# Node-table writes in two partition groups, el copied by ScalarE, clearing shared between GpSimd and VectorE, in a graph kernel

**Profile.** How to read it: one execution, slowest core, us unless ns; L and a number is a source line. 1 busy time by engine, 2 the same in 40 slices (tenths; PEclk the granted TensorE clock), 3 DMA queues, 4 the chain that set the end, 5 groups by cost and what they waited for, 6 DMA issues and landing times.

```text
span 3826.6 us, 61909 instructions
## 1 busy us (share of the span) xinstructions
PE 2496.8 (65%) x13358; PEld 1895.8 (50%) x13358; DVE 2270.4 (59%) x8888; ACT 812.6 (21%) x2626; POOL 2589.4 (68%) x2803
## 2 busy tenths in 40 slices
PE   1888556766666666676665666666766666666665
PEld 1454334554555555354554554555355555555553
DVE  4988455555555555556555555555665555555555
ACT  0554231111111111231111111111211111111112
POOL 1466547777777777267777777776477777777772
PEclk9999787878888887787878887878878788878878
DMA  1000012222222222122222222221122222222221
GB/s 56 1 0 0 1 49 52 52 52 53 53 52 52 53 52 53 26 52 52 53 52 52 53 52 52 53 53 47 46 53 53 52 52 53 53 52 53 52 53 45
DMA packets 96706, 176.89 MB, mean 46 GB/s; under 512 B 39554, under 2 KB 56840, under 8 KB 96402
## 3 DMA queue, kind: packets, MB, share of 16 engines
q0 software_dynamic: 75264, 159.11, 16.4%
q1 hardware_dynamic: 21394, 17.29, 1.6%
HBM read 168.06 MB, written 8.19 MB: 46 GB/s over the span
## 4 chain that ended last, share of the span: by engine, by line
POOL 33%; PE 23%; DVE 15%; issue 15%; DMA 5%; DVEq 4%; POOLq 3%; ACT 1%; SPq 1%; ACTq 0%
POOL rows L417 28%; PE banks L457 23%; POOL acc L366 5%; DMA rows<-table,idx 4%; DVE prod L956 2%; DVE mov L995 2%; DVE er_e L965 2%; DVEq L946 2%; DVE acc L820 2%; DVE mov L1000 1%; POOLq L362 1%; DVE score L987 1%; DMA er_b<-in_src 1%; DVE score L988 1%; DVE hit L952 1%
## 5 line engine op out<-in xcount | busy, mean ns | idle before, releaser
L417 POOL DMA_INDIRECT rows<-table,idx x2352 | 2313.1, 983 | 750.7 <-issue 707.4
L457 PE MATMUL banks<-mov,rows 128*128 128x240 f32 x4704 | 1446.2, 468 | 1056.7 <-DVE mov L1000 1054.0
L457 PEld LDWEIGHTS banks<-mov,rows 128*128 128x128 f32 x4704 | 1084.2, 243 | 1346.6 <-ACT agg_flat L1187 1182.1
L995 DVE TENSOR_SCALAR mov<-iota,relkey 128x192 f32<-128x192 f16 x2352 | 643.7, 334 | 4.9
L457 PEld LDWEIGHTS banks<-agg_flat,wrel_sb 128*128 128x128 f32 x2784 | 466.5, 213 | 10.8 <-issue 0.9
L457 PE MATMUL banks<-agg_flat,wrel_sb 128*128 128x168 f32 x2784 | 461.6, 329 | 0.3 <-ACT agg_flat L1187 0.2
L1187 ACT ACTIVATE agg_flat<-banks 128x240 f32<-128x240 f32 x1182 | 396.7, 365 | 282.2 <-PE banks L457 276.6
L1226 ACT ACTIVATE ex<-score 128x16 f32<-128x16 f32 x588 | 127.4, 217 | 1510.1 <-DVE score L990 1510.1
L987 DVE TENSOR_TENSOR score<-rows,er_e 128x16 f32<-128x16 f32 x588 | 111.3, 189 | 536.7 <-DMA rows<-table,idx 525.3
L1000 DVE TENSOR_TENSOR mov<-hit,ex 128x192 f32<-128x192 f32 x588 | 205.1, 349 | 369.8 <-ACT ex L1226 369.8
L820 DVE TENSOR_TENSOR acc<-acc,part 128x36 f32 x1218 | 241.7, 198 | 177.9 <-ACT part L1197 22.5
(11 more groups left out here) (181 smaller groups left out, 1626.3 us busy)
## 6 DMA issues: line engine op xcount, KB each, us to landing
rows<-table,idx POOLq DMA_INDIRECT x2352, 2.5
table<-rows SPq DMA_DIRECT2D x18, 257.8 KB
x_t<-h_t SPq DMA_DIRECT2D x1, 1600.0 KB, 6.9
er_b<-x_t SPq DMA_DIRECT2D x1, 1600.0 KB, 6.8
er_b<-in_x SPq DMA_DIRECT2D x1, 1562.5 KB
out_x<-er_b SPq DMA_DIRECT2D x2, 500.0 KB
out_x<-er_b SPq DMA_DIRECT2D x1, 562.5 KB
er_b<-in_edge_weight SPq DMA_DIRECT2D x1, 390.6 KB
```

The lines of the kernel that those rows point to most:

```text
L417: pool.indirect_dma_start(rows[:, t, 0:width], None, table[:, :], bass.IndirectOffsetOnAxis(ap=idx[:, b, t:t + 1], axis=0)).then_inc(gathe ...
L457: return nc.tensor.matmul(o, a, b, start=start, stop=stop)
L995: v.tensor_scalar(mov[:, t // GT, t % GT, 0:RC], iota16[:, 0:RC], relkey[:, bass.ds(sp_no * TS + t, 1)], None, ALU.is_equal)
```

**Timings so far.**

| what | value |
|---|---|
| time, median of 3 runs | 3847.42 us (3840.92 to 3851.41) |
| the profiled execution's own time | 3828.35 us |
| its span | 3826.6 us |
| busy share of PE, DVE, ACT, POOL | 65%, 59%, 21%, 68% |
| first gather of the three layers starts at | 546.14, 1657.96, 2741.03 us |
| flag `el_wide_set`, start of its instruction | 537.59, 1650.94, 2734.18 us |

**Task.**

```python
ht = jnp.einsum('nd,rdo->nro', h, W_rel[l])
h_rel = jax.ops.segment_sum(ht[src, etype], dst, num_segments=n) + h @ W_loop[l] + b_rel[l]
z = (h @ W_gat[l]).reshape(n, H, DH)
el = jnp.sum(z * attn_l[l], axis=-1)
er = jnp.sum(z * attn_r[l], axis=-1)
e = jax.nn.leaky_relu(el[src] + er[dst], 0.2)
ex = jnp.exp(e - segment_max(e, dst)[dst])
alpha = ex / segment_sum(ex, dst)[dst]
h_gat = segment_sum(alpha[:, :, None] * z[src], dst) + b_gat[l]
hc = jnp.concatenate([h_rel, h_gat], axis=1) @ W_fuse + b_fuse
...
h = jax.nn.relu(hc)
```

**Modification.** Each table write is split into two DMAs, of partitions 0 to 111 and 112 to 124. The sync engine waits for `pair_kept` (ScalarE's copy to `rows`) and no longer for `table_rows` or for an earlier write. ScalarE copies el from PSUM to `el_all` ahead of its copy to `rows`, and VectorE's copy is gone. GpSimd clears two planes of `acc`; VectorE clears `agg_flat` and the third plane of `acc`, between its two reductions for the largest el.

```diff
--- before.py
+++ after.py
@@ -68,6 +68,7 @@
 EMPTY = 1.0e-37
 OUT_PARTS = ((0, 8), (8, 16), (16, N // P))
 EPS = 1e-5
+SPLITS = ((0, 112), (112, P))
 SLOPE = 0.2
 
 
@@ -275,13 +276,11 @@
                     sp.wait_ge(S("h_set"), CHUNKS)
                     sp.dma_start(x1_dram, h_t[:, :]).then_inc(S("x1_saved"), 16)
                 for c in range(CHUNKS):
-                    sp.wait_ge(S("table_rows"), l * CHUNKS + c + 1)
-                    if c >= 2:
-
-                        sp.wait_ge(table_written[c % 2], 16 * (l * WRITES[c % 2] + c // 2))
+                    sp.wait_ge(S("pair_kept"), (l + 1) * CHUNKS + c + 3)
                     tiles, slot = min(CT, N // P - c * CT), c * CT
-                    sp.dma_start(tables[l][c * CH:c * CH + tiles * P, :].rearrange("(k p) f -> p k f", p=P),
-                                 rows[0:P, slot:slot + tiles, :]).then_inc(table_written[c % 2], 16)
+                    for a, b in SPLITS:
+                        sp.dma_start(tables[l][c * CH:c * CH + tiles * P, :].rearrange("(k p) f -> p k f", p=P)[a:b],
+                                     rows[a:b, slot:slot + tiles, :]).then_inc(table_written[c % 2], 16)
 
                 sp.wait_ge(S("el_wide_set"), l + 1)
                 sp.nop(nofuse=True)
@@ -376,7 +375,7 @@
                     add_sums()
                 else:
                     for k in range(2):
-                        pool.wait_ge(table_written[k], 16 * WRITES[k] * stage_no)
+                        pool.wait_ge(table_written[k], 16 * len(SPLITS) * WRITES[k] * stage_no)
                     pool.wait_ge(S("el_wide_set"), stage_no)
                     pool.nop(nofuse=True)
                     pool.load(wide, el_wide[0:1, :])
@@ -444,11 +443,7 @@
                         stage_features(c, tiles, b, c + k0, h_t[:, :], "h_set", c + (stage_no * CHUNKS + 1))
                 if stage_no < L:
 
-                    nc.gpsimd.memset(acc[:, 0:2, :], 0.0)
-                    nc.gpsimd.memset(acc[:, 2, :], EMPTY).then_inc(S("sums_cleared"), 1)
-
-                    pool.wait_ge(S("rows_major"), k0 + CHUNKS + 2)
-                    nc.gpsimd.memset(agg_flat[:, :], 0.0).then_inc(S("zeros_set"), 1)
+                    nc.gpsimd.memset(acc[:, 0:2, :], 0.0).then_inc(S("sums_cleared"), 1)
 
 
         @block.tensor
@@ -1019,6 +1014,9 @@
                     lk(v.tensor_reduce(small[0:P, 8:8 + H], els, AX, ALU.min))
                     v.tensor_scalar(small[0:P, H:2 * H], small[0:P, 8:8 + H], -1.0, None, ALU.mult
                                     ).then_inc(S("el_max"), 1)
+                    dve.wait_ge(S("rows_major"), stage_no * CHUNKS + CHUNKS + 2)
+                    v.memset(agg_flat[:, :], 0.0).then_inc(S("zeros_set"), 1)
+                    v.memset(acc[:, 2, :], EMPTY)
                     dve.wait_ge(S("el_max_t"), stage_no)
                     lk(v.tensor_reduce(small[0:2 * H, 16:17], bank[5][0:2 * H, 0:P], AX, ALU.max))
                     v.tensor_scalar(small[0:2 * H, 20:20 + 2 * H], ident[0:2 * H, 0:2 * H], small[0:2 * H, 16:17],
@@ -1117,14 +1115,7 @@
                             else:
                                 ins = v.tensor_tensor(h_t[:, cc], h_t[:, cc], er_b[:, 0, cc], ALU.add)
                             ins.then_inc(S("h_changed"), 1)
-                if stage_no < L:
-
-                    k0 = stage_no * CHUNKS
-                    for c, tiles, b in chunks(dve, LOOPED):
-                        dve.wait_ge(S("pair_kept"), c + (k0 + CHUNKS + 3))
-                        v.tensor_copy(el_all[:, bass.ds(c * CT, tiles), :], rows[0:P, bass.ds(c * CT, tiles), D:SPLIT]
-                                      ).then_inc(S("table_rows"), 1)
-                else:
+                if stage_no == L:
                     for c, tiles, b in chunks(dve, LOOPED):
                         squares_sum(c, tiles, c + CHUNKS)
                     dve.wait_ge(S("var_set"), 2 * CHUNKS)
@@ -1285,6 +1276,8 @@
                 for c, tiles, b in chunks(act, LOOPED):
                     act.wait_ge(S("rows_major"), c + (k0 + 3))
                     if stage_no < L:
+                        a_.activation(el_all[:, bass.ds(c * CT, tiles), :], pair[b][:, 0:tiles, D:SPLIT], ACT.Copy
+                                      ).then_inc(S("table_rows"), 1)
                         a_.activation(rows[0:P, bass.ds(c * CT, tiles), :], pair[b][:, 0:tiles, 0:SPLIT], ACT.Copy
                                       ).then_inc(S("pair_kept"), 1)
                     else:
```

**Effect.** New time over old: 0.9952, so close to no change.

The changed kernel takes 3826.2 us (median of 20 runs, 3807.71 to 3839.94). The kernel before, over 20 runs, takes 3843.63 us (3824.54 to 3861.91). The ratio is 0.9952, with a 95% interval of 0.9938 to 0.9966. By the ratio that is 18 us less, with an interval of 13 to 24 us; the two medians lie 17.4 us apart.

What follows compares the result with a forecast made beforehand. GpSimd paces the layers; only the three stage changes gain, bound afterwards by the flag. About 6 us gained less about 1 us for ScalarE's copies is net about 5 us, giving 3842 us, range 3831 to 3850.

Steps and rivals of the forecast that it cites:

- within 0.3%: Whole kernel: the time changes by no more than 0.3% either way; chance 0.77.
- Which wait ends last: Stage changes: table writes (until 2735.46) end after the flag (2734.33) before the change; afterwards the flag becomes the bound.
- The flag comes no earlier: Stage changes: the flag's transpose stays behind TensorE's 11.50 us er spread, so most of the ten microseconds freed is slack.
- the 0.3 us that the prediction estimated for these copies: Stage changes: ScalarE's extra el copies delay last chunk and er spread some 0.3 us each time, about 1 us in all.
- From the flag to the gather, 4 to 6 us: Stage changes: of 6.7 us between flag and first gather, loading the flag and branching need 4 to 6.
- The sum: Stage changes: 6.7 us less 4 to 6 gives back 0.7 to 2.7 us each, about 6 us in all.
- VectorE's held el copies: Stage changes: el copies stretch over 10.38 us beside GpSimd's clearing of acc, so table writes run until 2735.46.
- The way to a slower kernel: Stage changes: VectorE's clearings wait for GpSimd's, flag some 2 us later, about 3853 us; slower by over 0.3%: chance 0.05.

**Why the prediction was wrong.**

The forecast was 3842 us, about 5 us less, with "within 0.3%" as the likeliest case. The kernel became 18 us (13 to 24) faster, and at 3826.2 us lies below the range of 3831 to 3850. A small part of the distance is no fault of the mechanism: the forecast started from 3847.42 us, a median of three runs, and over 20 runs the kernel before takes 3843.63. From there the same 5 us would have given about 3838, still 12 us too much.

**The main cause.** In the kernel before, at each of three stage changes, GpSimd's first gather waited for the last table write to land. A write from 125 partitions moved at about 86 GB/s, with the DMA engines busy to three tenths; split into 112 and 13 partitions the same table moved at about 235 GB/s, with eight to nine tenths. The measure is the stretch from the start of GpSimd's last staging copy (its last share in preparing the table) to the start of its first gather, added up over the three stage changes. With the split alone put into the kernel before, it fell from 68.5 to 54.0 us and the time to 0.9956 of before; the whole change gives 53.2 us and 0.9952. With the split alone taken out of the changed kernel the stretch is 62.0 us and the ratio 0.9976. That the shape counts, and not the number of DMAs, was shown by a split into 63 and 62: 93.2 us, and 0.55% slower.

Why the shape counts was seen only through counts. A chunk written from 125 partitions leaves 5 packets under 512 B, one written as 112 and 13 leaves 29, and one written as 63 and 62 leaves 11, as if one such packet stood for each DMA engine in use. The Trainium skill, "DMA: Bandwidth & Descriptors", section "Why a DMA increments its semaphore by 16 and not by 1", states the rule that a DMA runs on the largest number of engines up to 16 that divides the slowest dimension of both its sides. That gives 5, 16 + 13 and 9 + 2, and the three counts agree with it. No view here shows the engines one by one.

**Which wait ends last: right, but in part by luck.** The prediction said that before the change the last table write, and not the flag (`el_wide_set`, which GpSimd reads ahead of its gathers), released the first gather, and that afterwards the flag would. It does: the gather then starts 1.9 to 2.0 us after the flag. But the reasons given were the earlier end of the last chunk and the waits taken away, and these were not enough: with both in place and one write per chunk the bytes still moved until after the flag, and the gather came 3.0 to 7.3 us behind it. It was the split, for whose effect on the rate the prediction had no term, that brought the writes ahead of the flag.

**The flag comes no earlier: right.** Its transpose stands behind the er spread on TensorE. Ahead of layers two and three the flag was set 15.5 us after the last staging copy in the kernel before and 15.7 us after it in the changed one (15.5 and 16.0 us ahead of layer one). With ScalarE's el copies alone put into the kernel before it was 15.7 to 16.0 us as well. That is 0.2 to 0.5 us later, near the 0.3 us that the prediction estimated for these copies, and 0.8 us in all against its 1.

**From the flag to the gather, 4 to 6 us: this step failed.** The sum took 6.7 us between flag and gather and estimated that 4 to 6 of them were needed to load the flag and branch, leaving 0.7 to 2.7 us to win. No row stood behind that estimate, since in the kernel before the flag was never the last to come. The runs showed 1.9 to 2.0 us from flag to gather when the flag is the last to come. What filled the rest was the landing of a slow write. The prediction let the writes of the kernel before run until 2735.46 us, which leaves 5.6 us to the gather at 2741.03 and looks like a long wake-up. But that time is the end of the row of their issue: the bytes moved until about 2739, and the gather followed some 2 us later. With 1.94 in place of 4 to 6 the same sum gives 6.7 - 1.9 - 0.2 = 4.6 us ahead of layer three, the 22.2 to 17.6 us of the traces; with 5.9 and 4.8 us ahead of the other layers it is 15.3 us, inside the measured interval. All terms of this sum are read from the two traces, so it shows where the time went and not why; the why rests on the kernels with the split alone and without it.

**The slow part was not seen.** The prediction gave VectorE's held el copies (10.38 us) and the waits of the writes for one another as the reasons for the late writes, and never asked why writing 1.65 MB took over 20 us. Moving the el copy to ScalarE alone cut the three stretches by 4.8 us and gave a ratio of 0.9985 (0.9967 to 1.0004). Putting the waits between the writes back into the changed kernel cost nothing (0.9949, stretch 17.6 us).

**The way to a slower kernel did not happen.** The prediction feared that VectorE's two clearings would wait for GpSimd's and run past the transpose. Ahead of layer three the first ran beside GpSimd's, by its row: it took 2.86 us from 2717.04 while GpSimd's lasted until 2719.53, and that is no longer than its size asks for. The second took 2.73 us alone for 3200 numbers per partition, which makes 2.87 us for the 3360 of the first. The second ended at 2723.25, well ahead of the transpose at 2727.51. With all clearing back on GpSimd the stretch stayed at 17.7 us.

**What to carry to other kernels.**

When a stage waits for a transfer, read the rate and busy share of the DMA engines in that window first. If the engines are busy to three tenths while the transfer holds everything up, as here, try a partition count that spreads over more engines, even if it takes two DMAs. Time a wake-up from a case in which that event is known to come last; the distance from the issue of a transfer holds its landing as well. A part of a change may be worth something on the slow path and nothing once another part has removed it, so the parts do not add up: over the three stage changes, 14.5 us for the split alone, 6.5 us for the rest alone, 15.3 us together. Whether a split into other good shapes would do as well as 112 and 13 was not tried.

**What the hardware showed beyond the expected.**

A tiny instruction of VectorE can be held until a GpSimd memset ends. In the changed kernel a negation of 125 x 4 numbers, which takes 0.17 us where no memset runs, takes 3.32 us and ends at 2719.55, when GpSimd's memset ends (2714.10 + 5.43 = 2719.53). Two reductions ahead of it, during the same memset, take their usual third of a microsecond, and a memset of VectorE's own beside it takes no longer than one that runs alone. The timeline of the changed kernel:

```profile
2714.10 5.43 POOL L446 MEMSET acc<- 128x6400 f32 x1
...
2715.63 0.33 DVE L1013 TENSOR_REDUCE small<-el_all 125x4 f32<-125x100 f32 x1 [8.95 <-ACT el_all L1279]
...
2715.87 0.33 DVE L1014 TENSOR_REDUCE small<-el_all 125x4 f32<-125x100 f32 x1
...
2716.23 3.32 DVE L1015 TENSOR_SCALAR small<-small 125x4 f32<-125x4 f32 x1
2717.04 2.86 DVE L1018 MEMSET agg_flat<- 128x3360 f32 x1
...
2720.52 2.73 DVE L1019 MEMSET acc<- 128x3200 f32 x1 [0.61 <-issue]
```

With all clearing on GpSimd and el copied by ScalarE, the same negation takes 8.86 us. The Trainium skill, "SBUF — State Buffer", section "Who interferes with whom", says that copies and scalar operations of VectorE can, under conditions on their operands, take the port pair that it shares with GpSimd as an exclusive lock, and that reductions on this chip do not; the durations here agree. The hold can be longer than the one memset running when the instruction comes: ahead of layers two and three, three memsets in a row held the el copies of the kernel before for 10.38 us. Ahead of layer one the copies came free after two of them, at 7.54 us, and the third held the negation behind them for 2.18 us. What decides between the two was not looked into.
